# Graph layer on one core: aggregating h before the weights, in transposed blocks of 1,024 rows

### What is the reference?

```python
# x: 4096 x 256 float32, adj: 4096 x 4096 int32 (0 or 1)
h = max(layernorm(x), 0)
mask = adj > 0
agg = mask @ h / max(rowsum(mask), 1)
self_f = h @ W_self + b_self
nb_f = agg @ W_nb + b_nb
out = x + relu(concat(self_f, nb_f) @ W_comb + b_comb)
```

### What does the change do?

h itself is split into high and low float16 halves (`ops`), which are now the stationary tiles, and the transposed mask moves, 512 columns at a time. The 4,096 output rows go in 4 blocks of 1,024 (512 of either half of the rows); a block has 8 units of 32 matmuls, and four banks ("quarters") for its sums. The names A11 to A22 stand for the mask's four parts by half of the output rows and half of the summed rows; the sums are the plain ones. The self product is made for the group of 512 rows before, between a unit's products, in float16 (16 matmuls: high and low h with high and low weights). For it h is transposed by DMA, four issues a group on ScalarE's queue. The sums are divided by the row counts, then multiplied with the folded neighbour weights in float32. The reciprocals of the counts lie over the partitions while the outputs have rows on the free axis, so they are stored to DRAM and read back broadcast. ScalarE makes all masks. GpSimd computes the normaliser from the moments (a power and two Newton steps) and issues the reloads of x and the output stores. The host lays out x and adj for this and undoes the output's layout. Added and kept lines only:

```diff
+A11, A12, A21, A22 = range(4)
+QUARTERS = ((1, 0), (1, 1), (0, 0), (0, 1))
+BANKS = 7
...
+        rdeg_wide = h_t[:, 0].rearrange("p d e s q n -> p (d e s q n)").bitcast(F32).rearrange("p (e n) -> p e n", e=2)
+        bank = [psum(f"bank{i}") for i in range(BANKS)]
+        misc = psum("misc")
...
+        def sum_bank(b, k):
+            return bank[(4 * b + k) % BANKS]
+        def nb_bank(b, k):
+            return misc if b < BLOCKS - 1 or k == 0 else bank[k + 1]
+        ps_wn, ps_ws, ps_colsum, ps_cols = (bank[2], bank[3]), (bank[4], bank[5]), bank[6], misc
...
+            load_raw(0)
+            load_raw(1)
+            load_x(2)
+            load_raw(2)
+            load_x(3)
+            load_raw(3)
+            for g in range(4, GROUPS):
+                load_x(g)
+            for step in range(4, 2 * UNITS):
+                load_raw(step)
...
+            pool.wait_ge(low_ready, GROUPS)
+            pool.dma_start(x_out[:, :, :, :], x_t[0]).then_inc(xt_landed, 16)
+            for b in range(BLOCKS):
+                pool.wait_ge(rdeg_ready, b + 1)
+                pool.dma_start(rd_dram[b].rearrange("e (p c) -> p e c", p=P),
+                               rdeg[:, :].rearrange("p (e c) -> p e c", e=2)).then_inc(rd_stored, 16)
+                if b == 0:
+                    pool.wait_ge(self_done, GROUPS - 1)
+                pool.wait_ge(rd_stored, 16 * (b + 1))
+                pool.dma_start(rdeg_wide, rd_dram[b:b + 1].rearrange("b e n -> b (e n)").broadcast_to([P, 2 * COLS])
+                               .rearrange("p (e n) -> p e n", e=2)).then_inc(rd_landed, 16)
+                for k, (side, half) in enumerate(QUARTERS):
+                    pool.wait_ge(out_ready, 4 * b + k + 1)
+                    pool.dma_start(out[b][:, half, side, :], x_out[:, half, side, :]).then_inc(stored, 16)
+                pool.wait_ge(stored, 64 * (b + 1))
+                if b < BLOCKS - 1:
+                    pool.dma_start(x_out[:, :, :, :], x_t[b + 1]).then_inc(xt_landed, 16)
...
+            def normalise(g):
+                act.wait_ge(shift_ready, g + 1)
+                if g >= 2:
+                    act.wait_ge(low_ready, g - 1)
+                for s in range(2):
+                    for side in range(2):
+                        k = 2 * s + side
+                        last = nc.scalar.activation(
+                            parts[:, g % 2, side, :, s, :],
+                            xs[:, g, k * D:(k + 1) * D].rearrange("p (h n) -> p h n", h=2), ACT.Relu,
+                            bias=shift[:, g, k:k + 1], scale=rstd[:, g, k:k + 1])
+                last.then_inc(h_ready, 1)
+            def take_high(g):
+                act.wait_ge(h_ready, g + 1)
+                for side in range(2):
+                    last = nc.scalar.copy(ops[:, side, :, 2 * g:2 * g + 2, 0, :], parts[:, g % 2, side])
+                last.then_inc(high_ready, 1)
+            def transpose_h(g):
+                act.wait_ge(low_ready, g + 1)
+                if g >= 2:
+                    act.wait_ge(self_done, g - 1)
+                for side in range(2):
+                    for half in range(2):
+                        act.dma_start_transpose(h_t[:, g % 2, half, side].rearrange("p s q n -> p (s q) n"),
+                                                ops[:, side, half, 2 * g:2 * g + 2].rearrange("p s q n -> p (s q n)")
+                                                ).then_inc(ht_landed[g % 2], 16)
+            def convert(step):
+                u, s = step // 2, step % 2
+                act.wait_ge(raw_landed[step % RAWS], 16 * (step // RAWS + 1))
+                if u >= RING:
+                    act.wait_ge(unit_done, u - RING + 1)
+                    act.wait_ge(sides_counted, u - RING + 1)
+                if u == 1:
+                    act.wait_ge(ws_ready, 1)
+                    act.wait_ge(cols_ready, 2)
+                nc.scalar.activation(mask[:, u % RING, A11:A22 + 1, s * COLS:(s + 1) * COLS],
+                                     raw[:, step % RAWS, :].rearrange("p (q n) -> p q n", q=4), ACT.Sigmoid,
+                                     bias=steep_bias[:], scale=2 * STEEP).then_inc(converted, 1)
...
+            for u in range(GROUPS):
+                convert(2 * u)
+                if u >= 2:
+                    take_self(u - 2, 0)
+                convert(2 * u + 1)
+                if u >= 2:
+                    take_self(u - 2, 1)
+                if u + 1 < GROUPS:
+                    take_high(u + 1)
+                transpose_h(u)
+                if u + 2 < GROUPS:
+                    normalise(u + 2)
+            for u in range(GROUPS, UNITS):
+                convert(2 * u)
+                if u == GROUPS:
+                    take_self(u - 2, 0)
+                if u == GROUPS + 1:
+                    take_self(u - 2, 0)
+                convert(2 * u + 1)
+                if u < GROUPS + 2:
+                    take_self(u - 2, 1)
 
...
+            def degree(b):
+                dve.wait_ge(deg_summed, b + 1)
+                nc.vector.tensor_scalar(deg[:], misc[:, 0:8], 1.0, H_SCALE, ALU.max, ALU.mult).then_inc(deg_taken, 1)
+                dve.wait_ge(deg_taken, b + 1)
+                if b > 0:
+                    dve.wait_ge(rd_stored, 16 * b)
+                nc.vector.reciprocal(rdeg[:], deg[:]).then_inc(rdeg_ready, 1)
+            def scale(b):
+                dve.wait_ge(rd_landed, 16 * (b + 1))
+                for k, (side, half) in enumerate(QUARTERS):
+                    if k < 3:
+                        dve.wait_ge(block_done[k], b + 1)
+                    else:
+                        dve.wait_ge(unit_done, GROUPS * (b + 1))
+                    nc.vector.tensor_tensor(scaled[:, k, :], sum_bank(b, k)[:, :], rdeg_wide[:, side, :],
+                                            ALU.mult).then_inc(scaled_ready, 1)
+            def finish(b, k):
+                side, half = QUARTERS[k]
+                own = xs[:, 2 * b:2 * b + 2, half * COLS + side * D:half * COLS + (side + 1) * D]
...
+            take_low(0)
+            take_moments(2)
+            dve.wait_ge(cols_summed, 1)
+            nc.vector.tensor_tensor(bias[:], ps_cols[:, 0:2], b_comb_cols[:], ALU.add).then_inc(cols_ready, 1)
+            nc.vector.tensor_scalar(unscale_cols[:, :], ps_cols[:, 2:4], 1.0 / H_SCALE, None,
+                                    ALU.mult).then_inc(cols_ready, 1)
+            dve.wait_ge(ws_high_ready, 1)
+            nc.vector.tensor_tensor(ws_split[:, 1], ws_scaled, ws_split[:, 0], ALU.subtract).then_inc(ws_ready, 1)
+            for u in range(GROUPS):
+                count(u)
+                if u + 1 < GROUPS:
+                    take_low(u + 1)
+                if u + 3 < GROUPS:
+                    take_moments(u + 3)
...
+            for b in range(BLOCKS):
+                degree(b)
+                scale(b)
+                if b < BLOCKS - 1:
+                    count(GROUPS * (b + 1))
+                    count(GROUPS * (b + 1) + 1)
+                for k in range(4):
+                    if b < BLOCKS - 1:
+                        count(GROUPS * (b + 1) + 2 + k)
+                    finish(b, k)
...
+            def product(u, k):
+                side, half = QUARTERS[k]
+                b, g = u // GROUPS, u % GROUPS
+                if k == 0:
+                    pe.wait_ge(converted, 2 * u + 2)
+                    if b == 0:
+                        pe.wait_ge(low_ready, g + 1)
+                if g == 0 and 4 * b + k >= BANKS:
+                    pe.wait_ge(scaled_ready, 4 * b + k - BANKS + 1)
+                for s in range(2):
+                    for j in range(2):
+                        for part in range(2):
+                            last = nc.tensor.matmul(sum_bank(b, k)[:, :], ops[:, j, half, 2 * g + s, part, :],
+                                                    mask[:, u % RING, 2 * side + j, s * COLS:(s + 1) * COLS],
+                                                    start=(g == 0 and s == 0 and j == 0 and part == 0),
+                                                    stop=(g == GROUPS - 1 and s == 1 and j == 1 and part == 1))
+                if k == 3:
+                    last.then_inc(unit_done, 1)
+                elif g == GROUPS - 1:
+                    last.then_inc(block_done[k], 1)
+            def self_half(g, half):
+                for c in range(KC):
+                    for part in range(2):
+                        for w_part in range(2):
+                            last = nc.tensor.matmul(
+                                misc[:, :], ws_split[:, w_part, c, half * P:(half + 1) * P],
+                                h_t[:, g % 2, c, :, :, part, :].rearrange("p e s n -> p (e s) n"),
+                                start=(c == 0 and part == 0 and w_part == 0),
+                                stop=(c == KC - 1 and part == 1 and w_part == 1))
+                last.then_inc(self_done if half else self_half_done, 1)
...
```

(247 more changed lines are left out.)

411 lines of the change are left out of this document (136 added, 275 removed).

### What did one profiled run look like?

The page is one execution under the profiler, slowest core; times in us unless marked ns, Lnnn a source line. Parts: engine busy times, 40 slices in busy tenths (PEclk is TensorE's granted clock), DMA queues, the critical chain, the costliest instruction groups (busy, mean ns, idle before and its releaser), DMA issues.

```text
span 305.9 us, 4489 instructions
## 1 busy us (share of the span) xinstructions
PE 296.8 (97%) x1296; PEld 140.2 (46%) x1296; DVE 209.0 (68%) x522; ACT 167.9 (55%) x229; POOL 30.1 (10%) x43
## 2 busy tenths in 40 slices
PE   8897999999999999999999999999999999999993
PEld 7643444444444444444444444444444444444441
DVE  3475787873686677677777666777777666777774
ACT  1376677777355566666655556666655555663000
POOL 0334344444200000000000000000000000000000
PEclk9999999999999999999999999999999999999999
DMA  6788889633198879878887988797987885001010
GB/s 190 253 272 312 312 330 420 264 137 137 29 319 321 310 269 423 292 301 308 330 307 287 394 320 321 261 418 277 291 343 320 312 282 235 0 0 69 17 34 17
DMA packets 13334, 76.76 MB, mean 251 GB/s; under 512 B 1552, under 2 KB 3216, under 8 KB 5136
## 3 DMA queue, kind: packets, MB, share of 16 engines
q1 hardware_dynamic: 11744, 72.49, 64.4%
q10 hardware_dynamic: 1584, 4.20, 3.4%
HBM read 72.48 MB, written 4.19 MB: 251 GB/s over the span
## 4 chain that ended last, share of the span: by engine, by line
PE 93%; DVE 3%; DMA 1%; issue 1%; ACT 1%; DVEq 0%; ACTq 0%
PE acc L579 70%; PE ps_zs L522 18%; PE ps_ht L516 2%; DMA x_sb<-x 1%; DVE h_space L467 1%; PE ps_zs L504 1%; DVE mask L393 1%; PE acc L541 1%; DVE moments L347 0%; PE acc L532 0%; DVE z L388 0%; ACT s_sb L263 0%; ACT h_space L252 0%; DVE w_fold L479 0%; DVE w_fold L482 0%
## 5 line engine op out<-in xcount | busy, mean ns | idle before, releaser
L579 PE MATMUL acc<-z,mask 128*128 128x512 f16 x1024 | 222.1, 379 | 0.0
L579 PEld LDWEIGHTS acc<-z,mask 128*128 128x128 f16 x1024 | 97.8, 98 | 117.5 <-issue 0.6
L322 ACT ACTIVATE mask<-raw,steep_bias 128x2048 f16<-128x2048 int32 x56 | 109.1, 1999 | 0.0
L316 ACT COPY w_fold<-acc 128x256 f32<-128x256 f32 x32 | 11.9, 373 | 102.2 <-PE acc L579 102.2
L522 PE MATMUL ps_zs<-w_fold,h_space 128*128 128x512 f32 x128 | 60.7, 598 | 2.0 <-DVE z L388 2.0
L467 DVE TENSOR_TENSOR h_space<-h_space 128x1024 f16<-128x1024 f16 (+2 forms) x96 | 45.1, 470 | 3.3
L467 DVE TENSOR_TENSOR h_space<-mask 128x2048 f16<-128x2048 f16 x32 | 39.0, 1220 | 0.6
L244 POOL TENSOR_TENSOR s_sb<-s_sb,bias 128x256 f32 x32 | 27.0, 845 | 42.6 <-ACT s_sb L263 42.6
L472 DVE TENSOR_SCALAR deg<-ps_ht 128x1 f32<-128x1 f32 x32 | 5.1, 158 | 37.7 <-PE ps_ht L584 37.7
L522 PEld LDWEIGHTS ps_zs<-w_fold,h_space 128*128 128x128 f32 x128 | 21.9, 190 | 19.0 <-issue 15.5
L262 ACT CAST z<-ps_zs 128x256 f32 (+1 forms) x32 | 11.9, 372 | 21.7 <-PE ps_zs L522 21.6
(11 more groups left out here) (45 smaller groups left out, 83.1 us busy)
## 6 DMA issues: line engine op xcount, KB each, us to landing
raw<-adj_t SPq DMA_DIRECT2D x64, 1024.0 KB, 6.0
x_sb<-x SPq DMA_DIRECT2D x8, 512.0 KB, 4.5
out<-x_sb ACTq DMA_DIRECT2D x7, 512.0 KB, 7.7
mask<-w_comb SPq DMA_DIRECT2D x2, 256.0 KB, 5.6
out<-x_sb ACTq DMA_DIRECT2D x4, 128.0 KB, 1.7
mask<-w_nb_t SPq DMA_DIRECT2D x1, 256.0 KB, 4.1
mask<-w_self_t SPq DMA_DIRECT2D x1, 256.0 KB, 5.3
mask<-b_comb SPq DMA_DIRECT2D x1, 128.0 KB, 5.9
```

The source lines that it names most:

```text
L322: nc.scalar.activation(mask_halves[:, slot, :], raw[:, slot, :], ACT.Sigmoid, bias=steep_bias[:], scale=2 * STEEP).then_inc(converted, 1)
L579: last = nc.tensor.matmul(acc[b][:, :], mask[:, k, j * P:(j + 1) * P], z[:, j, :], start=(j == 0), stop=(j == T - 1))
```

### What were the times without the change?

| | before |
|---|---|
| median time | 309.67 us |
| profiled execution's span | 305.9 us |
| TensorE matmul busy | 296.8 us (97%) |
| VectorE busy | 209.0 us (68%) |
| ScalarE busy | 167.9 us (55%) |
| GpSimd busy | 30.1 us (10%) |
| DMA moved | 76.76 MB, mean 251 GB/s |

### What happened to the run time?

New time over old: 1.189, so slower.

The kernel after takes 366.35 us (median of 4 runs, 365.81 to 367.1) against 308.9 us before (median of 4): 1.189 times, 95% interval 1.182 to 1.196. It is slower by 57 us. The profiled execution's span went from 305.9 to 364.4 us. Blocks and units are counted from 0 here, as in the code: blocks 0 to 3, each of 8 units.

The account below looks back on a forecast made before the run. TensorE was taken to hold 271 us, with waits added: 25 (head) + 271 + 9 (stalls) + 19 (first units) + 15 (tail) = 339 us; with the median some 3 us above the span and some overlap, 338 us, range 316 to 358 us.

Parts of the forecast that it names:

- TensorE's own work: First sum to last: sums 222 us, self matmuls 28 us, neighbour matmuls 28 us, 7 us of them later; about 271 us.
- Head of 25 us: Before the first sum: some 4.5 MB land in 19.5 us, then moments, bias and two mask conversions of 2.0 us each.
- ScalarE sets the pace of the first eight units: Conversions, normalising, copies and four transposing issues take 12.8 us a unit against TensorE's 10.4 us; 19 us over eight units.
- A stall of 3 us at each of three blocks: Blocks 1 to 3: fourth quarter's bank waits for the reciprocals' DRAM trip, 6.9 us of work covering; 9 us in all.
- Tail of 15 us: After the last sum: DRAM way 5 us, scaling 1, neighbours 7, finish and store 4, of which 2 hidden.
- Some waits overlap: Whole kernel: overlapping waits offset the profiled span lying some 3 us under the median, so 339 us became 338 us.

### Why the forecast had the direction and missed the size

**The main cause, shown.** The change made the kernel 57 us slower because TensorE now waits for two things that the kernel before did not have: ScalarE, which is held while it issues the DMA transposes of h, and the reciprocals of the row counts, which go to DRAM and back at each block's end. With the transposes issued from SyncE instead, all else the same, the kernel took 349.1 us instead of 366.35; with the division by a constant, so that nothing waited for the trip, 338.7 us; with both, 315.1 us. 51 of the 57 us are these two waits.

By stretches of the profiles, after against the kernel with both edits: up to the row counts of the first block, block 0, 127.5 and 105.5 us (22 us: ScalarE held); from there to those of block 1 65.9 us in both; from these to the last row counts, those of block 3, 145.0 and 124.8 us (20 us: the trip); from the last row counts to the end 26.0 and 16.5 us (9.5 us: the trip again, and the clock behind it).

**What is left of 6 us** is a bad exchange with both waits gone. TensorE's own stretch, 274 us, is 13 us shorter than the 287 us before: 128 float16 self matmuls and 32 float32 neighbour matmuls in place of transposes and 64 float32 products. The head is 10 us longer (24.0 against 14.1 us to the first product that counts), as a block's sums need masks, h and the bias, and so is the tail (14.5 against 4.7 us), as neighbour products of a whole block, their finish and their stores stand behind the last sum.

Point by point:

- *TensorE's own work, 271 us from first to last sum:* right. Its matmuls at full clock make 270.5 us (1,152 in float16 at 0.216 us, 24 in float32 at 0.86 us, 1 us of row counts). With both waits gone the stretch was 274 us (24.0 to 298.1 us), 2.6 us of the rest in the first 40 sums, which took 11.2 us and would take 8.6 us at full clock.
- *Head of 25 us, as the bias stands behind the third group of x:* right, 23.8 us. That group's moments ran at 18.2 us, and conversions began right after the bias.
- *ScalarE sets the pace of the first eight units, a transposing issue taken at 1 us, 19 us in all:* right for the usual unit, 12.3 us measured against 12.8 forecast; an issue took 1.36 us (median). **Failed for the first unit**, where every issue was priced alike: there two took 6.7 and 9.5 us, beside the first loads (349 GB/s from 20 to 40 us, 207 GB/s from 60 to 110 us). The first unit lasted 20.9 us for 6.9 us of sums. From the first sum to the first row counts it took 103.7 us, 26 us more than TensorE's own 77.8 us: 26 us in place of 19, of which 22 us went with both waits gone.
- *A stall of 3 us at each of three blocks, 9 us:* **the step that failed most.** The mechanism was right, the trip's price was not: 9.9 us were allowed for it, of which 6.9 us were to be covered by other work. The small store was priced by one of 1.7 us from the last 25 us of the kernel before, behind its loads; under load it took 6.2 and 7.1 us (1.9 us in the idle tail). The broadcast, 7.6 and 6.2 us, was priced right at 7.7 us. The holes were 8.7 and 8.2 us, and behind them 1.7 and 1.3 us more went to a lower clock (56 sums in 13.97 and 13.59 us, where they took 12.25 us in block 1). Block 1 had no hole: with self products still between its quarters it had 10.6 us of other work, and its trip was shorter, 9.7 us from the row counts to the first scaling against 15.2 us in block 2. 20 us in place of 9.
- *Tail of 15 us, of it 6 us for the trip and the first scaling, 7 us for the neighbour matmuls, 2 us for what of finish and store nothing hides:* **failed**, 24.0 us after the last sum. The first part was right: 6.7 us. The neighbour matmuls behind it took 10.0 us at a granted clock of 0.71 (7.1 us at full clock where nothing waited for the trip). What followed them took 7.4 us: 1.8 us until the last store was issued and 5.6 us from there to the end, against 2.1 us before for a store of half the size on ScalarE's queue. With both waits gone it still took 7.3 us.
- *"Some waits overlap", which took 4 us off the sum:* borne out, and more. On top of the 315.1 us with neither wait, ScalarE's wait alone cost 23.6 us (338.7 us with the division by a constant, one run), the trip alone 34.0 us (349.1 us with the issues on SyncE) and both 51.3 us, 6 us less than their sum. 2.8 us of this is block 1, where the trip stalls TensorE only once the transposes are out of ScalarE's way.

In the trace of after the terms are 23.8 + 270.5 + 26 + 20 + 24 = 364 us, against 25 + 271 + 19 + 9 + 15 = 339 us: the 25 us that were missed are 7 us in the first units, 11 us in the stalls and 9 us in the tail, less 2 us in the first two terms.

The Trainium skill, "DMA: Bandwidth & Descriptors", section "Anatomy of one DMA — SWDGE (gpsimd) path", puts a fixed cost of some 2 us on each such transfer, most of it the confirmation of the last write. The idle tail agrees, 1.9 us for the store of 4 KB; beside the adjacency loads the same store took 6.2 and 7.1 us. The same page of the Trainium skill, section "Latency and other measured facts", has HBM access rising from 0.2 to 2 us at high load; that gives the direction, but no run here separates HBM from the queues of the DMA engines.

**What stays open:** why the first transposing issues are so long. With at most two loads under way the longest fell from 9.5 to 5.0 us, in one profile, but no run separates full queues from a slow transfer.

### What carries over to other kernels?

Count what an engine must issue as well as what it computes: a DMA transpose holds the engine that issues it, so it belongs on one that nothing waits for. A value that must change axis at a block's end is on the path of every block and of the tail; price its way through DRAM by transfers under that stretch's own load, not by one in the idle tail, and give it as much other work to hide behind. When work moves from a stage before the large sum to one behind it, add up head and tail too: here 13 us of TensorE's time were bought with 20 us of them.

### What did the runs show of the hardware?

- A DMA transpose of four 128x128 float16 tiles held its issuing queue for 1.36 us on ScalarE and 1.31 us on SyncE (medians of 32, at least 1.2 us), against 0.35 us for a plain store of the kernel before; with the first loads under way up to 9.5 us on the one and 9.0 us on the other.
- TensorE's granted clock was lower behind the long waits. In the stretch from 209 to 223 us, behind the hole in block 2, it was 0.86 on average, in the tail 0.71, a mix of 2.4 GHz and 1.2 GHz, where the kernel without the trip stayed at 1.00 (rows of the view by stretches, first after, then without the trip):

```profile
209.00:223.00 14.00, 13.65 (x56) 5.87 (x57) 9.04 (x12) 6.94 (x4) 0.00 (x0) 0.86 0.41 154
...
347.00:357.00 10.00, 9.97 (x16) 4.04 (x16) 5.33 (x8) 0.00 (x0) 1.08 (x2) 0.71 0.12 45
```

```profile
322.00:330.00 8.00, 7.30 (x18) 2.96 (x16) 6.12 (x10) 0.00 (x0) 2.19 (x4) 1.00 0.38 132
```
